# A two-queue setup and boundary masks made inside the first gather stage of a four-layer graph network

### What is the reference?

```python
edge_index = jnp.stack([src, dst])
h = jnp.maximum(_layernorm(x, axis=-1), 0.0)
x = x + _L0_gnn_ref(h, edge_index, ...)                # attention, 4 heads x 32
h = jnp.maximum(_layernorm(x, axis=-1), 0.0)
x = x + _L1_gnn_ref(h, edge_index, edge_attr_64, ...)  # attention with edge features
h = jnp.maximum(_layernorm(x, axis=-1), 0.0)
x = x + _L2_gnn_ref(h, edge_index, edge_type_8, ...)   # one of 8 matrices by edge type
h = jnp.maximum(_layernorm(x, axis=-1), 0.0)
x = x + _L3_gnn_ref(h, edge_index, ...)                # attention, 4 heads x 128
return x
```

```python
m = jnp.maximum(jax.ops.segment_max(att, tgt, num_segments=num_nodes), 0.0)
ex = jnp.exp(att - m[tgt])
denom = jax.ops.segment_sum(ex, tgt, num_segments=num_nodes) + (num_edges - deg)[:, None] * jnp.exp(-m)
```

### Which lines change?

**Setup.** SP issues the eleven index loads alone, with the types last. ACT issues the 41 others on its own queue: first thirteen wide ones, then, once a small tile is cleared, the 28 columns, counted on a semaphore of their own (`cloads`). DVE clears the tiles that the loads fill first and everything else after. It then works by arrival: weights first, then indices, then the stored rows, then the bias row. PE turns the three index tables over at one word, into `BK[4]` and `BK[0]`, and DVE copies them to their places at the end.

**Masks.** The stage `masks()` and its `end_phase` are gone. A class `Masks` does the same computation within `phase_a(0, None)`, on nine tiles that are the last 7056 columns of `HT`, in pieces at the end of an engine's work on a chunk: SP loads at chunk 1 and stores at chunks 8 and 15; DVE has pieces at chunks 3, 4, 6, 8, 10 and 12; PE at 5, 7, 9 and 11. ACT waits for the stores before it writes chunk 35, the first one whose columns of `HT` the tiles took. SP waits for the stores at the stage's end.

The core of the difference:

```diff
@@ setup, SP @@
-            sp.wait_ge(mem, 1)
+            sp.wait_ge(mem, 2)
             load(D_flat[0:FULLQ, :], dst[0:FULLQ * 256].rearrange("(q j) -> q j", j=256))
...
-            load(W0s[:, :], W0)
-            load(W1ns, W1n)
...
-            sp.wait_ge(v, 1)
+            sp.wait_ge(rows_made, 1)
@@ setup, DVE @@
+            link(dve.memset(AR[:, 5632:5660], 0.0))
+            dve.nop().then_inc(mem, 1)
             for tile, value in ((D_flat, N), (Dn_flat, N), (Dp_flat, N), (S_flat, 0), (Ty_flat, 0)):
...
+            dve.wait_ge(wloads, WIDE_LOADS)
...
+            dve.wait_ge(pe, 1)
...
+            dve.wait_ge(loads, 16 * 11)
+            for f, i in ((fD, D_flat), (fDn, Dn_flat), (fS, S_flat)):
+                link(dve.tensor_copy(f, i))
...
+            dve.nop().then_inc(i_in, 1)
...
+            dve.wait_ge(pe, 5)
...
+            dve.nop().then_inc(bias_made, 1)
@@ setup, ACT @@
+            load(W3s[:, :, :], W3.rearrange("f (h c) -> f h c", h=H))
+            load(W0s[:, :], W0)
...
+            act.wait_ge(mem, 1)
+            for h in range(H):
+                hp = slice(h * HC, (h + 1) * HC)
+                column(BK0[hp, h:h + 1], as0[h, :])
...
@@ setup, PE @@
-            te.wait_ge(v, 4)
-            for k, f in enumerate((fS, fG, fO)):
-                if k:
-                    te.wait_ge(v, 4 + k)
+            te.wait_ge(i_in, 1)
+            for f, ps in ((fS, BK[4][:, 0:NT]), (fG, BK[4][:, NT:2 * NT]), (fO, BK[0][:, 0:NT])):
...
+            te.wait_ge(w_out, 1)
+            te.wait_ge(cloads, COLUMN_LOADS)
@@ Masks, SP @@
+            if c == 1:
+                for h in range(H):
+                    sp.dma_start(self.bu[h * PARTS:(h + 1) * PARTS, :],
+                                 CUR.rearrange("a (c n) -> (a c) n", n=PL)).then_inc(self.loaded, 16)
...
+            if c == 8:
+                sp.wait_ge(self.made, 1)
+                sp.dma_start(BM[0:6 * P, :].rearrange("(i p) n -> p i n", p=P),
+                             HT[:, EP - MASK_COLS:EP - 3 * PL].rearrange("p (i n) -> p i n", n=PL)).then_inc(self.stored, 16)
+                sp.dma_start(BMR, self.row[0:1, 0:3 * P]).then_inc(self.stored, 16)
+            if c == 15:
+                sp.wait_ge(self.made, 2)
+                sp.dma_start(BM[6 * P:7 * P, :], self.degree).then_inc(self.stored, 16)
@@ Masks, ACT @@
+            if c == FIRST_MASKED:
+                act.wait_ge(self.stored, 48)
@@ after phase_a(0, None) @@
-    masks()
-    end_phase()
     stats(0)
```

More of the change, by code:

```diff
@@ L78, in program @@
     BM = dram("BM", (7 * P, PL))
+    BMR = dram("BMR", (1, 3 * P))
     sb = nc.alloc_sbuf_tensor
@@ L209, in _ @@
             load(Dp_flat[FULLQ:FULLQ + 1, 0:REST + 1], dst[FULLQ * 256 - 1:E].rearrange("(q j) -> q j", q=1))
-            load(W0s[:, :], W0)
-            load(W1ns, W1n)
[L212 to L229, removed]
-            sp.wait_ge(v, 1)
+            load(Ty_flat[0:FULLQ, :], etype[0:FULLQ * 256].rearrange("(q j) -> q j", j=256))
+            load(Ty_flat[FULLQ:FULLQ + 1, 0:REST], etype[FULLQ * 256:E].rearrange("(q j) -> q j", q=1))
+            sp.wait_ge(rows_made, 1)
             for row, tile in ((CUB, cUb), (CUR, cU), (CNR, cN), (TYR, fTyb)):
@@ new lines, in _ @@
+            link(dve.tensor_copy(cUb, cU))
+            link(dve.tensor_copy(fTyb, fTy))
+            for r, tile in enumerate(type_masks):
+                link(dve.tensor_scalar(tile, fTy, float(r), None, ALU.is_equal))
+            dve.nop().then_inc(rows_made, 1)
+            dve.wait_ge(pe, 5)
+            ps = BK[5]
+            for i in (0, 2):
+                link(dve.tensor_copy(brow[:, i * F:(i + 1) * F], ps[0:1, 2 * P:3 * P]))
+                link(dve.tensor_tensor(brow[:, (i + 1) * F:(i + 2) * F], brow[:, i * F:(i + 1) * F], g3b[0:1, :], ALU.mult))
@@ L327, in _ @@
+            for part in range(3):
+                link(dve.tensor_copy(bparts[part], brow))
+                if part < 2:
+                    link(dve.tensor_copy(bback, bparts[part]))
+                    link(dve.tensor_tensor(brow, brow, bback, ALU.subtract))
+            dve.nop().then_inc(bias_made, 1)
+            for ints, cols in ((SRC, BK[4][:, 0:NT]), (GDST, BK[4][:, NT:2 * NT]), (ENDO, BK[0][:, 0:NT])):
                 link(dve.tensor_copy(FT.rearrange("p (q two) -> p two q", two=2),
-                                     BK[4][:, 0:NT].rearrange("p (two q) -> p two q", two=2)))
+                                     cols.rearrange("p (two q) -> p two q", two=2)))
@@ L757, in phase_a @@
         dsrc = {1: T2, 2: T2, 3: T3}.get(l)
+        masks = Masks() if l == 0 else None
         with nc.Block() as block:
@@ L844, in body @@
                         dense_sp(sp, ph, j, k)
+                    if l == 0:
+                        masks.sp(sp, c)
                     if l == 3 and not first:
@@ L877, in _ @@
                         sync_wait(sp, x_st[i], 16 * NCH)
+                    sp.wait_ge(masks.stored, 48)
             @block.vector
@@ L905, in body @@
                     last.then_inc(s_st, 1)
+                    if l == 0:
+                        masks.dve(dve, c)
                 chunks(dve, body, 2 if ph == 0 else 1)
```

239 lines of the change are left out of this document (137 added, 102 removed).

### What does the profiler show before the change?

How to read it: one execution, slowest core, us unless ns; L and a number is a source line. 1 busy time by engine, 2 the same in 40 slices (tenths; PEclk the granted TensorE clock), 3 DMA queues, 4 the chain that set the end, 5 groups by cost and what they waited for, 6 DMA issues and landing times. The chain is left out here.

```text
span 3985.6 us, 48159 instructions
## 1 busy us (share of the span) xinstructions
PE 2801.5 (70%) x8712; PEld 1347.0 (34%) x8712; DVE 3014.2 (76%) x11838; ACT 2179.3 (55%) x6749; POOL 2539.9 (64%) x2318
## 2 busy tenths in 40 slices
PE   1565651554699983666677777888888599379997
PEld 1222220211244431444344443444444333134443
DVE  3344435666599987999899998999999433589997
ACT  0222220122488873888788885777777455123333
POOL 1777770566567752666677776777777477147777
PEclk9888885555799996888777788999999699689998
DMA  2999992777455543766655544555555255289996
GB/s 72 266 280 276 276 274 94 188 192 186 113 160 163 163 146 95 214 211 210 183 156 153 156 140 138 160 160 161 163 162 162 74 164 160 85 274 327 326 325 228
DMA packets 742417, 741.12 MB, mean 186 GB/s; under 512 B 98065, under 2 KB 530610, under 8 KB 742116
## 3 DMA queue, kind: packets, MB, share of 16 engines
q1 hardware_dynamic: 698212, 650.88, 53.2%
q0 software_dynamic: 43904, 87.17, 8.8%
HBM read 486.78 MB, written 254.11 MB: 186 GB/s over the span
## 5 line engine op out<-in xcount | busy, mean ns | idle before, releaser
L707 PE MATMUL Q<-WW,U3T 128*128 128x256 f32 x1568 | 490.1, 467 | 0.0
L773 POOL DMA_INDIRECT ARENA<-T,IDX x392 | 390.2, 995 | 127.3 <-issue 103.9
L606 POOL TENSOR_TENSOR X<-X,be2b 128x512 f32<-128x512 f32 x196 | 237.0, 1209 | 266.3 <-ACT UU L676 176.4
L707 PEld LDWEIGHTS Q<-WW,U3T 128*128 128x128 f32 x1568 | 343.7, 230 | 151.2 <-issue 98.5
L887 DVE TENSOR_TENSOR X<-X,c0b 128x512 f32<-128x512 f32 x196 | 136.1, 695 | 298.1 <-DMA X<-in_x_dram 296.7
L1539 POOL DMA_INDIRECT T<-ARENA,ENDN x196 | 196.9, 1004 | 210.2 <-DVE ARENA L1481 154.4
L643 ACT ACTIVATE U<-X,SMnm,SMr 128x128 f32<-128x128 f32 x784 | 320.4, 481 | 0.0
L901 DVE BATCH_NORM_STATS2 STS<-ARENA 128x6 f32<-128x128 f32 x784 | 169.5, 279 | 166.5 <-DMA ARENA<-T,IDX 166.5
L773 POOL DMA_INDIRECT ARENA<-in_x_dram,SRC x196 | 203.7, 1039 | 143.1 <-POOLq L98 77.3
L1712 PE MATMUL BK<-ARENA,W2T 128*128 128x512 f32 x392 | 220.8, 669 | 103.8 <-DVE ARENA L1830 103.8
L965 PE MATMUL BK<-ident,ARENA 128*128 128x128 f32 x588 | 105.0, 308 | 260.3 <-DMA ARENA<-in_x_dram,GDST 227.9
(11 more groups left out here) (267 smaller groups left out, 7867.9 us busy)
## 6 DMA issues: line engine op xcount, KB each, us to landing
ARENA<-AL SPq DMA_DIRECT2D x296, 256.0 KB
T<-X SPq DMA_DIRECT2D x196, 258.0 KB, 3.6
ARENA<-T SPq DMA_DIRECT2D x196, 258.0 KB
X<-T SPq DMA_DIRECT2D x196, 258.0 KB
T<-X SPq DMA_DIRECT2D x196, 256.0 KB, 3.1
X<-in_x_dram SPq DMA_DIRECT2D x195, 256.0 KB, 5.8
out_dram<-O SPq DMA_DIRECT2D x195, 256.0 KB, 2.7
T<-ARENA SPq DMA_DIRECT2D x98, 258.0 KB
```

The lines of the kernel that those rows point to most:

```text
L606: pool.tensor_tensor(x, x, be2b[:, :].unsqueeze(1).broadcast_to([P, G, F]), ALU.add).then_inc(d_xb, 1)
L707: last = te.matmul(Q[:, g, :], U3T[s5 % 2][:, g * P:(g + 1) * P], WW3[:, :], start=False, stop=g % 2 == 1)
L773: pool.indirect_dma_start(out=SR[b][:, g, :], out_offset=None, in_=source, in_offset=bass.IndirectOffsetOnAxis(ap=index[:, c * G + g:c * G ...
```

### How fast was the old version?

| | us |
|---|---|
| median of three runs | 4015.15 |
| lowest and highest | 4007.57 and 4020.22 |
| the profiled execution | 3987.35, of which the span is 3985.6 |
| setup in it | 0 to 78.25 |
| first gather stage | 78.25 to 612.52 |
| masks | 612.52 to 641.76 |
| statistics | 641.76 to 655.83 |

### What did the forecast say?

The gather stage was bound by POOL's issuing and the data, nearly meeting; setup index loads by one DMA engine of sixteen. Setup -30.5, masks -29.2, gather stage +13 gave -46.7: 4015.15 to 3968.4 us, range 3944 to 3992.

### Did it help?

The edit saved 0.98% of the run time.

| | before | after |
|---|---|---|
| median, us | 4015.81 | 3973.85 |
| lowest and highest | 4007.57 and 4020.22 | 3964.47 and 3981.89 |
| the profiled execution (span) | 3987.35 (3985.6) | 3964.47 (3962.7) |
| setup | 78.25 | 46.85 |
| first gather stage | 534.27 | 546.22 |

The ratio of after to before is 0.9902, with a 95% interval of 0.9883 to 0.9921: 42 us less, where 47 were forecast. 3968 was forecast, 3973.85 came. Inside the program the statistics start 48.7 us earlier, 2 us better than the forecast's 46.7, but the profiled execution is only 22.9 us shorter. The rest went in two later stages that the prediction had left out of its sum: in this pair of profiles the first weighted stage is 11.6 us longer and the second gather stage 13.5.

A forecast was written before the change was run, and what follows sets the result against it.

The forecast's parts named there:

- L: Setup: the moment the index loads are complete for DVE, forecast at 26.7 us, bounds 22.7 and 31.
- Rivals 2 and 4: Setup: 2, columns come last, gain only 22, 3977, chance 0.08; 4, ACT issues cost several times SP's, 4032, chance 0.03.
- three terms: First gather stage: DVE instructions hidden, gathers on POOL 4 us, transfers on SP's queue 9 us; sum +13.
- The place matters more: First gather stage: mask loads and large store on SP's queue delay the fourth x tile; 9 us, bounds 0 and 14.
- Gathers held on POOL: First gather stage: POOL's gathers take longer beside DVE's mask instructions; 4 us taken, 6 at most.
- POOL cannot win back what it loses: First gather stage: POOL's delay behind late x tiles stays in the stage's length; part of the 9 us for transfers.
- the waits at two chunks: First gather stage: POOL idles until the store of D, behind the eight loads and the large store.
- The signs by POOL's waits for D: First gather stage: only 4.9 and 3.7 us of POOL's idling end with D's store, yet that store is close behind.
- its own two terms: Whole program: likeliest case's bounds, 3953 from gains 34.5 and 29.2 with growth 2, 3984 from 22 and 29.2 with 20.
- 1 (the stage swallows its work, growth of 3 or less): First gather stage: slack absorbs the new mask work, growth 3 or less, time 3957; chance 0.12.
- 3 (gathers shut out): First gather stage: gathers blocked for every long mask instruction's length, 12 us in all, growth 21, time 3976; chance 0.08.
- 5 (nothing gained): Setup and masks: slowed index loads cancel the overlap, pieces cost as much as the masks' stage, time 4015; chance 0.03.

The follow-up runs named there:

- on ACT's queue: Changed kernel with the masks' eight loads and three stores issued by ACT instead of SP, in the same chunks: 3942.58 us, ratio 0.9878 to the kernel before.
- the kernel of the last experiment: Changed kernel with masks' transfers issued by ACT, 96-row index loads, and DVE's small instruction put behind the second gather stage's statistics: 3968.18 us, ratio 0.9949 to before.
- the doubled pieces: Changed kernel with ten more long mask instructions on DVE, results unused, at chunks 5, 7 and 14 of the first gather stage: 3948.9 us, single run.

### Why the prediction came out so

- **Setup, 30.5 forecast, 31.4 measured.** These points held: index loads complete 26.7 against 26.08, the small products 30.4 against 29.42, the bias row L + 9.6 against L + 9.25, DVE's end L + 20.0 against L + 19.8, the first load of x 47.7 against 46.85. ACT's queue was slower than said, the last issue ends at 20.76 and not 18.5 (0.45 to 0.86 for each instead of 0.43), and it cost nothing, for PE asks for the columns only at 29.4. Rivals 2 and 4 fall with these rows: ACT's issues ran beside SP's.
- **Masks' stage, 29.2.** It went as a whole.
- **Gather stage, +13 forecast (2 to 20), +12.0 in the profile after, 7 on average over three profiles of each kernel.** The size is within the bounds, but two of its three terms had the wrong reason or size. "The place matters more" failed: on ACT's queue the growth is 10.9 us, no less. In its place stands DMA time: the stage's DMA engines were 93% busy, the prediction worked out 9.9 us of all engines beside its term, and the large store once more cost 5 to 9 for its 6.0. Gathers held on POOL were put at 4; on average of three profiles each POOL's busy time grew by 3, which is within its scatter, and twice the pieces cost nothing visible. "POOL cannot win back what it loses" is not borne out: the waits at two chunks came as said, 1.95 us for the store of D and 5.57 for PE's transposes, but without them the stage was as long. The signs by POOL's waits for D were read from one profile, and in two further ones of the kernel before these waits are about twice as long.
- **What was left out.** The sum took the later stages as unchanged, with no term and no range for them. The second gather stage is 16.7 us longer over three profiles of each kernel. Of this 7 us are chunks that fall into step with POOL's additions; the rest, by difference, goes with gathered rows that come late, and the cause of that is open. This is the step that failed: the change leaves the code there as it was, but not the moment at which the engines meet. With it the stages make -31.0 + 7.3 - 29.1 + 16.7 = -36.1, where these profiles' spans differ by 36.2 and the timed runs by 42.0 and 40.7.
- **Luck in the number.** -46.7 was forecast and -42.0 came. The first gather stage's growth was put some 6 us too high, and that took up a third of what the later stage cost. The range reached a few us further on either side than its own two terms give (3953 and 3984, less and plus 6); the result lies inside either way.
- **Rivals.** 1 (the stage swallows its work, growth of 3 or less): in pairs of profiles of the two kernels the growth is 4 to 12; only the kernel of the last experiment comes below that. 3 (gathers shut out): falls with the doubled pieces, although the lock itself is real, and cost its time in another stage and on the other engine. 5 (nothing gained): falls with the result.

The kernel on ACT's queue fits this account: no held chunks and a second gather stage of 474.0 us, 2.5 over the mean of before, in its one profile. 30.9 + 29.1 - 7.8 - 2.5 = 49.7, and 51.0 were measured.

### What carries over to other kernels?

Where the DMA engines are as busy as here, 93%, price moved transfers by the DMA time that they need of all 16, and ask of the queue only whether an issue is late; moving them to another queue did not shorten the stage here. Look also, in every stage behind a shifted one, for engines that can hold each other up and now meet at another moment: compare the median with the longest duration of instructions that nobody touched. And a stage that moves in front of others is judged by the start of the next stage first and by the end of the program second, for here the two differ by 26 us in one pair of profiles.

### What did the runs show of the hardware?

- An addition on POOL (128x512, 1.35 us) holds an instruction of DVE with two SBUF inputs about until it ends: 0.15 us became 1.22, 0.35 became 1.28. Statistics of 0.28 us, with one input, kept their time beside it. The trace counts the held time as DVE's busy time, so no wait shows it.
- The held pattern repeats itself to 0.01 us (1.44 us of idling, 1.35 us of addition, 11.1 us from chunk to chunk), and with one small instruction moved behind four statistics (0.8 us) a pattern of the same kind, at 10.5 us, stands in 28 chunks instead of 6.
- Loads of 97 rows kept the issuing queue itself busy. The first, with its rest of one row, was issued in 1.12 us, the second, behind it, in 6.24; as 96 rows, one row and the rest the second took 0.93 us.
